# Attention and feed-forward on eight cores: sigmoid as one function, inverse deviations by GpSimd powers, and work of the feed-forward stage dealt out anew among ScalarE, VectorE and GpSimd

## The diff under test

The sigmoid becomes one activation function. Inverse deviations of the second, third and fourth normalisation, and of the first from tile 5 on, are made by GpSimd, with an addition and a power. The third normalisation from tile 5 on moves from VectorE to ScalarE. The receptance mix of groups 1 to 3, one fused instruction on VectorE, becomes a scaled copy on ScalarE and an addition on GpSimd. The output sums `x + layernorm` of tiles 0 to 14 move from GpSimd to VectorE. Key products wait for the key mixes, receptance products for the receptance mixes. Slots of the feed-forward stage are set anew.

```diff
-FK0 = 316
+FK0 = 317
...
-EARLY_SLOT = {"stats3": 54, "rstd3": 56, "norm3": 58, "tx": 60}
-MASK_OFF = 7
-ITEM0 = {1: 320, 2: 345, 3: 369}
-ITEM_STEP = {1: 3, 2: 2, 3: 3}
-ITEM_SLOT = {"ld": -6, "stats3": -1, "rstd3": -1, "norm3": 1, "tx": 3}
-MIX_START = {1: 337, 2: 358, 3: 382}
+EARLY_SLOT = {"stats3": 55, "rstd3": 62, "norm3": 58, "tx": 60}
+MASK_OFF = 6
+ITEM0 = {1: 319, 2: 341, 3: 366}
+ITEM_STEP = {1: 4, 2: 2, 3: 2}
+ITEM_SLOT = {"ld": -8, "stats3": -1, "rstd3": -1, "norm3": -1, "tx": 3}
+MIX_START = {1: 336, 2: 358, 3: 381}
...
-POOL_STEP = 3
+POOL_STEP = 4
 DIF_LEAD = 3
-OUT_LAG = {"ff": 2, "rstd4": 2, "nb4": 3, "t2": 3, "ob": 5, "store": 12, "res": 0}
-WF_SLOT = {"wfk": 305, "wfr": 316, "wfv": 327}
+RMIX_LAG = 5
+SMIX_LAG = 3
+OUT_LAG = {"ff": 2, "rstd4": 2, "nb4": 2, "t2": 3, "ob": 6, "store": 9, "res": -2}
+WF_SLOT = {"wfk": 304, "wfr": 322, "wfv": 327}
...
                         elif j == 0:
-                            pe.wait_ge(S["mix"], sup)
+                            pe.wait_ge(S["mix"], 8 * sup)
...
+                        elif j == 0:
+                            pe.wait_ge(S["mixr"], 8 * sup)
...
                 ve.scalar_tensor_tensor(xk_home[sup][:, c * 512:(c + 1) * 512], d, mus[:, 8 + c:9 + c], xp,
-                                        ALU.mult, ALU.add)
-                last = ve.scalar_tensor_tensor(d, d, mus[:, c:c + 1], xp, ALU.mult, ALU.add)
-                if c == 7:
-                    last.then_inc(S["mix"], 1)
+                                        ALU.mult, ALU.add).then_inc(S["mix"], 1)
+
+            def mix_receptance(gp, u):
...
+                gp.wait_ge(S["mud"], u - 7)
+                gp.wait_ge(S["mix"], u - 7)
+                gp.tensor_tensor(d, mixfs[u % 2][:, 0:512], xp, ALU.add).then_inc(S["mixr"], 1)
+
+            def scaled_difference(sc, u):
...
+                sc.wait_ge(S["dif"], u + 1)
+                if u >= 10:
+                    sc.wait_ge(S["mixr"], u - 9)
+                sc.activation(mixfs[u % 2][:, 0:512], xr_half[sup % 2][:, c * 512:(c + 1) * 512], AF.Copy,
+                              scale=mus[:, c:c + 1]).then_inc(S["mud"], 1)
...
+            def outputs(eng, g):
...
+                eng.wait_ge(S["t2"], g + 1)
+                eng.wait_ge(S["res%d" % (g % 6)], 16 * (g // 6 + 1))
+                eng.tensor_tensor(res_tile(g)[:, lo:1024], res_tile(g)[:, lo:1024], ffb[:, fo + lo:fo + 1024],
+                                  ALU.add).then_inc(S["ob" if g < 15 else "obl"], 1)
...
-                sc.activation(r, PSf[:, col:col + 512], AF.Exp, bias=0.0, scale=-1.0).then_inc(empty_sem("fr", u), 1)
-                sc.drain()
-                sc.activation(r, r, AF.Ln, bias=1.0, scale=1.0)
-                sc.drain()
-                sc.activation(r, r, AF.Exp, bias=0.0, scale=-1.0).then_inc(S["sig"], 1)
+                sc.activation(r, PSf[:, col:col + 512], AF.Sigmoid).then_inc(empty_sem("fr", u), 1)
...
+                    i = tile_at(n, "norm3")
+                    if i is not None and i >= 5:
+                        sc.wait_ge(S["nb3"], i - 4)
+                        sc.wait_ge(S["mm"], mm_no("tx", i - 2) if i >= 7 else mm_no("qt", NT - 1))
+                        sc.activation(xl2_part(i, 0, 1024), x2_tile(i), AF.Identity, bias=stat2(st3, i, 15, 1),
+                                      scale=stat2(st3, i, 14, 1)).then_inc(S["xl2"], 1)
...
+            def rstd_pool(gp, tab, done):
+
+                gp.tensor_scalar(tab[:, 14:15], tab[:, 13:14], EPS, 1.0, ALU.add, ALU.mult)
+                gp.drain()
+                gp.tensor_tensor(tab[:, 14:15], tab[:, 14:15], CH, ALU.pow).then_inc(S[done], 1)
+
+            def scaled_mean(gp, tab, done):
+
+                gp.drain()
+                gp.tensor_scalar(tab[:, 15:16], tab[:, 12:13], tab[:, 14:15], -1.0, ALU.mult, ALU.mult).then_inc(
+                    S[done], 1)
```

More of the change, by code:

```diff
@@ L99 @@
 CAST_STEP = 8
-FULL_SLOT = 334
+FULL_SLOT = 332
 SPLIT = 640
@@ L135, in slot_table @@
             table[("dif", n - DIF_LEAD)] = 8 * sup + c
+            table[("rmix", n + RMIX_LAG)] = 8 * sup + c
+            table[("smix", n + SMIX_LAG)] = 8 * sup + c
         table[("dif", DIF0 + DIF_STEP * c)] = c
@@ L338, in build_nc @@
             mixf = xl2a.ap().bitcast(F32)
+            mixfs = (mixf, tabs)
             ffb = sneg[:, 0:2048]
@@ L528, in sync_program @@
                         lo = SPLIT if g == 15 else 0
-                        sync.wait_ge(S["ob"], g + 1)
+                        if g < 15:
+                            sync.wait_ge(S["ob"], g + 1)
+                        else:
+                            sync.wait_ge(S["obl"], 1)
                         sync.dma_start(out=d_out[g * 128:(g + 1) * 128, lo:1024], in_=res_tile(g)[:, lo:1024]).then_inc(
@@ L800, in stats3 @@
                     ve.wait_ge(S["ld%d" % ((i - 5) % 5)], 16 * ((i - 5) // 5 + 1))
+                if i >= 7:
+                    ve.wait_ge(S["nb3"], i - 6)
                 ve.bn_stats(stat2(st3, i, 0, 6), x2_tile(i)[:, 0:512])
@@ L807, in norm3 @@
                 ve.wait_ge(S["rstd3"], i + 1)
-                if 1 <= i < 5:
+                if i >= 1:
                     ve.wait_ge(S["mm"], mm_no("tx", i - 1))
[L810 to L813, removed]
                 ve.tensor_scalar(xl2_part(i, 0, 1024), x2_tile(i), stat2(st3, i, 12, 1),
@@ L832, in mix_chunk @@
                 ve.scalar_tensor_tensor(xk_home[sup][:, c * 512:(c + 1) * 512], d, mus[:, 8 + c:9 + c], xp,
-                                        ALU.mult, ALU.add)
-                last = ve.scalar_tensor_tensor(d, d, mus[:, c:c + 1], xp, ALU.mult, ALU.add)
-                if c == 7:
-                    last.then_inc(S["mix"], 1)
+                                        ALU.mult, ALU.add).then_inc(S["mix"], 1)
+            def mix_receptance(gp, u):
+                sup, c = divmod(u, 8)
+                d = xr_half[sup % 2][:, c * 512:(c + 1) * 512]
+                xp = bass.AP(x2T, x2_home[sup] + c * 520 + 7, [[8320, 128], [1, 512]])
+                gp.wait_ge(S["mud"], u - 7)
+                gp.wait_ge(S["mix"], u - 7)
+                gp.tensor_tensor(d, mixfs[u % 2][:, 0:512], xp, ALU.add).then_inc(S["mixr"], 1)
+            def scaled_difference(sc, u):
+                sup, c = divmod(u, 8)
+                if u == 8:
+                    sc.wait_ge(S["mix0"], 32)
+                    sc.wait_ge(empty_sem("q1", NT - 1), empty_cnt("q1", NT - 1))
+                sc.wait_ge(S["dif"], u + 1)
[3 more added lines that the diff above has]
+                              scale=mus[:, c:c + 1]).then_inc(S["mud"], 1)
             def difference(gp, u):
@@ L880, in pool_mix @@
                                        bass.AP(x2T, 519, [[8320, 128], [520, 8], [1, 1]])).then_inc(S["mix0"], 1)
+            def outputs(eng, g):
+                lo = SPLIT if g == 15 else 0
+                fo = (g % 2) * 1024
+                eng.wait_ge(S["t2"], g + 1)
+                eng.wait_ge(S["res%d" % (g % 6)], 16 * (g // 6 + 1))
+                eng.tensor_tensor(res_tile(g)[:, lo:1024], res_tile(g)[:, lo:1024], ffb[:, fo + lo:fo + 1024],
+                                  ALU.add).then_inc(S["ob" if g < 15 else "obl"], 1)
             def ff_out(ve, u):
@@ L885, in ff_out @@
                 ve.wait_ge(S["mm"], mm_no("fv", u))
-                ve.wait_ge(S["sig"], u + 1)
+                ve.wait_ge(empty_sem("fr", u), empty_cnt("fr", u))
                 if u == 0:
@@ L951, in vector_program @@
                     i = tile_at(n, "norm3")
-                    if i is not None:
+                    if i is not None and i < 5:
                         norm3(ve, i)
@@ L971, in vector_program @@
                                          ALU.add).then_inc(S["obv"], 1)
+                    g = tile_at(n, "ob")
+                    if g is not None and g < 15:
+                        outputs(ve, g)
                     u = tile_at(n, "mix")
@@ L1011, in x2T_out @@
                     if o == 0 and sup == 3:
-                        sc.wait_ge(S["mix"], 1)
+                        sc.wait_ge(S["mixr"], 8)
                         sc.wait_ge(S["dif"], 17)
@@ L1092, in scalar_program @@
                                           AF.Copy).then_inc(empty_sem(kind, t), 1)
+                    u = tile_at(n, "smix")
+                    if u is not None:
+                        scaled_difference(sc, u)
                     u = tile_at(n, "fk")
@@ L1101, in scalar_program @@
                         x2T_out(sc, i)
+                    i = tile_at(n, "norm3")
[4 more added lines that the diff above has]
+                                      scale=stat2(st3, i, 14, 1)).then_inc(S["xl2"], 1)
                     t = tile_at(n, "rstd1")
-                    if t is not None:
+                    if t is not None and t < 5:
                         sc.wait_ge(S["mv1"], t + 1)
                         rstd_of(sc, st1, t, "rstd1")
[L1106 to L1109, removed]
```

(34 more changed lines are left out.)

## The computation

```python
def _layernorm(x, axis=-1, eps=1e-5):
    m = jnp.mean(x, axis=axis, keepdims=True)
    v = jnp.var(x, axis=axis, keepdims=True)
    return (x - m) / jnp.sqrt(v + eps)

def _L0_ffn_ref(x, W_r, W_k, W_v, mu_r, mu_k):
    x_prev = jnp.concatenate([jnp.zeros((B, 1, C), x.dtype), x[:, :-1, :]], axis=1)
    xr = mu_r * x + (1.0 - mu_r) * x_prev
    xk = mu_k * x + (1.0 - mu_k) * x_prev
    r = jax.nn.sigmoid(jnp.einsum('btc,dc->btd', xr, W_r))
    k = jnp.einsum('btc,dc->btd', xk, W_k)
    k_act = jnp.square(jax.nn.relu(k))
    return r * jnp.einsum('btc,dc->btd', k_act, W_v)

x = x + _layernorm(attention(_layernorm(x), w_qkv, w_out))
x = x + _layernorm(_L0_ffn_ref(_layernorm(x), W_r, W_k, W_v, mu_r, mu_k))
```

## Baseline

| | before |
|---|---|
| time, median of 3 runs | 721.2 us (718.22 to 729.11) |
| profiled execution: its time, span of its slowest core | 718.14 us, 716.6 us |
| TensorE matmul busy | 605.1 us (84%) |
| VectorE busy | 542.9 us (76%) |
| ScalarE busy | 534.1 us (75%) |
| GpSimd busy | 276.4 us (39%) |
| chain that ended last, by engine | PE 50%, DVE 17%, issue 10%, ACT 7%, DVEq 6% |

### One profiled run, no edit

One profiled execution on the slowest core, in us unless ns is written; L12 is line 12 of the kernel. 1 busy time (PEld: TensorE's weight loads), 2 busy tenths in 40 slices (PEclk: granted clock), 3 DMA queues, 4 the chain that ended last, 5 costly groups with the idle time before them and its releaser, 6 DMA issues.

```text
span 716.6 us, 15819 instructions; the slowest of 8 cores (711.0 to 716.6 us)
## 1 busy us (share of the span) xinstructions
PE 605.1 (84%) x4593; PEld 326.1 (45%) x4680; DVE 542.9 (76%) x1092; ACT 534.1 (75%) x1060; POOL 276.4 (39%) x251
## 2 busy tenths in 40 slices
PE   0878889889889899998988999896977898798994
PEld 0434445445555554545555554453533343343441
DVE  3663688999989988889888889867459739839334
ACT  2125779979989989888988898988846493684874
POOL 3552031341341353574375356311063175254404
PEclk9999999999999999999999999998998899899997
DMA  6999789989889989899898978699833317350233
GB/s 154 176 193 165 140 158 173 155 177 167 139 168 171 140 173 174 153 169 178 170 166 175 171 129 165 141 250 284 194 118 78 129 36 229 119 177 27 91 118 118
DMA packets 202739, 111.21 MB, mean 155 GB/s; under 512 B 181408, under 2 KB 184736, under 8 KB 202272
## 3 DMA queue, kind: packets, MB, share of 16 engines
q1 hardware_dynamic: 197536, 95.52, 61.1%
q0 software_dynamic: 5120, 14.68, 14.2%
HBM read 62.99 MB, written 23.59 MB: 121 GB/s over the span
## 4 chain that ended last, share of the span: by engine, by line
PE 50%; DVE 17%; issue 10%; ACT 7%; DVEq 6%; DMA 5%; POOL 2%; ACTq 2%; SPq 0%; POOLq 0%
PE PS L545 20%; PE PS L608 7%; PE PS L699 6%; PE PS L730 5%; DMA wbig<-wqkv 4%; PE PS L629 4%; PE PS L742 3%; PE PS L538 3%; DVEq L894 2%; DVE sneg L791 2%; ACT Pn L995 2%; DVE tmpAB L772 2%; DVE tmpAB L769 2%; PE PS L757 2%; DVE PT L834 1%
## 5 line engine op out<-in xcount | busy, mean ns | idle before, releaser
L791 DVE CUSTOM_DVE_ANT_0 sneg<-PS,mqs 128x640 f32<-128x640 f32 (+1 forms) x272 | 215.9, 814 | 57.4 <-PE PS L608 54.7
L995 ACT ACTIVATE Pn<-sneg,nm 128x640 bf16<-128x640 f32 (+1 forms) x272 | 220.6, 813 | 18.8 <-DVE nm L791 18.7
L1161 POOL TENSOR_TENSOR kqnat<-tmpAB 128x512 bf16<-128x512 f32 x74 | 94.3, 1277 | 261.0 <-DVE tmpAB L772 257.8
L545 PE MATMUL PS<-wbig,xll 128*128 128x512 bf16 x730 | 173.5, 379 | 10.3 <-DVE tmpAB L772 8.6
L608 PE MATMUL PS<-kT,qEO 128*128 128x128 bf16 (+3 forms) x646 | 109.4, 274 | 9.1 <-DVE nm L791 8.3
L545 PEld LDWEIGHTS PS<-wbig,xll 128*128 128x128 bf16 x768 | 69.5, 98 | 82.7 <-issue 11.9
L608 PEld LDWEIGHTS PS<-kT,qEO 128*128 128x128 bf16 x656 | 53.8, 98 | 50.9 <-issue 20.1
L699 PE MATMUL PS<-wout_b,oTs 128*128 128x512 bf16 x257 | 61.1, 378 | 4.9 <-issue 2.3
L757 PE MATMUL PS<-wbig,xll 128*128 128x512 bf16 x250 | 59.6, 390 | 5.1 <-DVE sneg L892 4.6
L629 PE MATMUL PS<-v_nat,PT 128*128 128x64 bf16 x1344 | 61.6, 193 | 0.1
L769 DVE TENSOR_TENSOR tmpAB<-PS,sb_tabs 128x512 f32<-128x512 f32 x74 | 50.8, 687 | 13.4 <-PE PS L558 8.4
(11 more groups left out here) (100 smaller groups left out, 991.0 us busy)
## 6 DMA issues: line engine op xcount, KB each, us to landing
xb<-x_ext SPq DMA_DIRECT2D x20, 512.0 KB, 5.5
x2spill<-xb SPq DMA_DIRECT2D x17, 512.0 KB, 2.9
wbig<-wqkv POOLq DMA_DIRECT2D x12, 512.0 KB, 23.6
wbig<-wff SPq DMA_DIRECT2D x12, 512.0 KB, 5.4
kT<-x2spill SPq DMA_DIRECT2D x9, 512.0 KB, 7.0
out<-kT SPq DMA_DIRECT2D x9, 512.0 KB, 3.0
tmpAB<-x2spill SPq DMA_DIRECT2D x7, 512.0 KB, 6.4
v_nat<-x2spill SPq DMA_DIRECT2D x7, 512.0 KB, 8.7
```

What stands on the lines that cost most here:

```text
L545: last = pe.matmul(PSf[:, col:col + 512], xlt_part(t, c * 128, 128), wslice(base, c, lo, 512), start=(c == 0), stop=(c == 7))
L791: ve.tensor_tensor_reduce(out=sneg[:, dst + lo:dst + 640], in0=PSf[:, col + lo:col + 640], in1=mqs[:, mcol + lo:mcol + 640], scale=-0.125, ...
L995: sc.activation(Pn[:, dst + lo:dst + 640], sneg[:, src + lo:src + 640], AF.Exp, bias=nm[:, hc:hc + 1], scale=-1.0, accum_out=rs[:, hc:hc + ...
L1161: gp.tensor_tensor(dst[:, (i % 2) * 512:(i % 2) * 512 + 512], tmpA[:, toff:toff + 512], tmpB[:, toff:toff + 512], ALU.add).then_inc(S["nat ...
```

## On the chip

Slower: a run takes 4.8% more time than it did.

| | before | after |
|---|---|---|
| time, median | 724.6 us (718.2 to 729.1, 4 runs) | 760.7 us (755.6 to 773.2, 4 runs) |
| ratio to before | | 1.048, 95% interval 1.030 to 1.065 |
| profiled execution: its time, span of its slowest core | 718.1 us, 716.6 us | 757.9 us, 756.3 us |
| last row maximum of attention ends | 510.2 us | 568.0 us |
| from there to the end (feed-forward alone) | 206.4 us | 188.3 us |

The kernel became slower by 4.8%.

A forecast was written before the change was run, and what follows sets the result against it. VectorE, in program order, was taken to set the three feed-forward mixing stretches where TensorE idles 24.6 us. Idle time (15 us), clock (2 to 3) and tail (1 to 2) gave 721.2 - 19 = 702 us, range 691 to 714 us.

The forecast's parts named there:

- attention stays within 2 us: Attention, before the feed-forward stage: its time was to change by no more than 2 us.
- The way to the other side: Attention and mixing stretches: GpSimd late with deviations VectorE needs, 1.3 us in 17 tiles, 22 us; ends at 724 us.
- The sum of the feed-forward stage: Feed-forward: 15 us of TensorE's 24.6 us idle back, 2 to 3 us of clock, 1 to 2 us at the tail.
- the sum for the kernel: Whole kernel: 721.2 - 19 = 702 us, with attention within 2 us.
- The output sums on VectorE: Feed-forward: 15 output sums added to VectorE, estimated at 1.3 us each, 19 us.
- the forecast's own terms: VectorE: 24 receptance mixes (30.4 us) and 12 late normalisations (near 1 us each) go, 15 output sums (19 us) come.
- the three fullest stretches: Feed-forward, where the next group of rows is mixed: VectorE should lose some 25 to 30 us of 85.
- The slower receptance chain over ScalarE and GpSimd: Feed-forward: receptance products come 8 units after key products, so the slower chain should be hidden.

## Review

### Why the prediction was wrong

The prediction was 702 us, in a range of 691 to 714 us, with a chance of 0.07 for slower by over 2%. The kernel went from 724.6 to 760.7 us.

**Main cause: in attention a drain on GpSimd waits for a weight cast to land.** The change computes the first normalisation's inverse deviation on GpSimd as addition, drain, power. GpSimd also issues the 24 casts of the feed-forward weights, and one of them stands one slot ahead of that deviation in each of 12 tiles. In all 12 the power started 0.13 to 0.22 us after the cast had landed, with 1.5 to 5.9 us of idle time since the addition. VectorE waits for that power before it does its next row maxima, so the tile waits too: 28.7 to 33.1 us instead of 25.3 to 27.2, and 25.4 again once the casts are out. From the residual addition of one tile to that of the eleventh after it, it took 340.7 us where it had taken 286.9. With a semaphore in place of this one drain the changed kernel took 705.3 us against 747.4 (both with plain instead of transposing DMAs for the attention weights), and with all drains kept but every second cast moved away from them, 704.1 us. Neither remedy was measured with the transposing DMAs kept; the loss itself was 31 us with plain DMAs on all sides (716.4 to 747.4 us).

**What the stalls brought with them.** The 11 stalls in those 11 tiles sum to 40.9 us, and the tiles lost 53.8. From 130 to 472 us the granted clock was 0.94 where it had been 1.00. On a core whose clock stayed at 1.00 from 130 to 280 us (plain DMAs), the first five of the tiles took 27.6 to 28.7 us instead of 30.1 to 31.0, at stalls of 1.0 to 2.2 us instead of 2.2 to 2.5. In both versions without these stalls the clock was back at 1.00. The two shares were not measured apart.

**The step that failed: "attention stays within 2 us".** It moved by 57.8 us. The powers were counted as work on an engine with room to spare, and so they are: 605 ns each, and with the casts out of the drain's way attention is back within 4 us (its last row maximum ends at 513.6 us, before at 510.2), which is still more than 2. What was not priced is the drain, and the casts in the same engine's program were not looked at together with it. The diff shows the drain and the kernel shows the casts, 24 of them at every eighth slot; both could be read before.

**The way to the other side was the right one, with the wrong size and reason.** It was said that GpSimd would be late with deviations that VectorE waits for, at 1.3 us a tile, 22 us in all. The wait is there, but its cost is 340.7 - 286.9 = 53.8 us in 11 tiles, 4.9 us a tile, of which 3.7 us are idle time at the drain, and it comes from DMAs in flight, not from GpSimd's many additions and powers in one order. The time to which this rival led, 724 us, was too low for the same reason.

**The sum of the feed-forward stage held, the sum for the kernel did not even without the stall.** The prediction had 15 us of TensorE's idle time, 2 to 3 us of clock and 1 to 2 us at the end, 19 in all. After attention, TensorE's idle time fell from 36.3 to 22.1 us and its busy time by 3.8 us as the granted clock went from 0.93 to 0.96; the stage is 18.1 us shorter. What the end of the stage gave by itself was not read. The output sums on VectorE, estimated at 1.3 us, took 1.35 us on average. VectorE's busy time after attention fell by 17.6 us (127.0 to 109.4); the forecast's own terms make 30.4 + 12 - 19 = 23 us, and it had spoken of 25 to 30 us in the three fullest stretches. The slower receptance chain over ScalarE and GpSimd was hidden: none of TensorE's waits after attention was for it. With the stall gone the whole change was worth 14 us, not 19: 704.1 us beside 718.3 us for the kernel before on the same chip (its transposing DMAs replaced in the first only), ratio 0.979. The feed-forward stage is 17 us shorter there and attention ends 3 us later. On the other chip the version with the semaphore was 11 us below the kernel before (705.3 and 716.4 us, both with plain DMAs).

**A wait that was larger and did not matter.** ScalarE's wait for the second deviation grew from 15.5 to 49.6 us. It is 49.6 us as well in the version that took 704.1 us. A sum of waits does not give its price; that the tiles were back at 25.4 us once the casts had ended, with the same powers going on, does.

**What stays open.** The first deviation alone on GpSimd, put into the kernel before, made it 19 us slower (737.3 beside 718.3 us), where 37 to 57 had been expected. The stall is shorter there in the later tiles with a cast, 3.2 to 3.9 us against 4.5 to 5.9, and the cast goes out earlier ahead of the addition, 1.5 us against 0.7; whether the other moved deviations and the new slots add to the loss was not measured.

The Trainium skill, GPSIMD Engine Reference, section "Instruction dispatch", says that consecutive instructions of GpSimd are no barrier between its cores, and asks for a wait on the producer's semaphore where one reads partitions that another core wrote in the instruction before. Here the power reads the same column that the addition wrote, so the page does not say that this place needs a fence. The run with such a semaphore shows that it is cheap: the power started 0.33 us after its addition did, and in the trace with the drain 6.05 us after.

### What to carry to other kernels

Before a drain is put on an engine that also issues DMAs, look for the DMAs ahead of it in that engine's program: each one in flight can turn the drain into a wait for its landing. Where one small result has to be ready for the next instruction, a semaphore raised by its producer can stand in for the drain without that wait; or the DMAs go to slots after which the engine waits for something else anyway. When an instruction is moved to an engine "with room", price its waits and fences there, not only its work, and ask who stands behind its result in order.

### What the runs showed of the hardware

- GpSimd's drain waits until a DMA that GpSimd issued has landed, not only until it is issued. Twelve casts of 256 KB landed 4.0 to 6.6 us after their issue, and the instruction behind the drain started 0.13 to 0.22 us after that each time. The issue itself was busy 0.5 to 0.6 us there, and other instructions of GpSimd ran beside the transfer without waiting: with the semaphore in the drain's place a power started at 324.89 us, 4.3 us before its cast landed.
- The first deviation on GpSimd, whose power started 0.5 us before the first cast was issued, also had 1.49 us of idle time at its drain; with the semaphore in its place there was none, but then the first drain that was left, at 125 us and with no cast in flight, had 1.73 us. Later drains of the changed kernel with no cast in flight had at most 0.23 us. What the first one waits for stays open.
- A power on a 128x1 column takes 0.55 to 0.96 us on GpSimd (0.605 on average of 65), an addition 0.18 to 1.04 us (0.309 on average).
